# A fused attention and mixture-of-experts block on eight cores: another order of work and transfers in its head

### What does this kernel compute?

```python
def attention(x, Wq, Wk, Wv, Wo, rel_emb):          # x: 512 x 128, 16 heads of 64
    scores = einsum('bhqd,bhkd->bhqk', q, k)
    position_bias = rel_emb[rp_bucket(k_pos - q_pos)]   # constant beyond a distance of 91
    weights = softmax(scores + position_bias)
    return merge_heads(weights @ v) @ Wo

mod = (silu(c) @ wmod).reshape(8, 6, 1, -1)         # sa, ca, ga, sb, cb, gb
h = layernorm(x) * (1 + ca) + sa
x = x + ga * attention(h, ...)
h = layernorm(x) * (1 + cb) + sb
x = x + gb * (top1_of_2_experts(h) + shared_expert(h))   # each 128 -> 512 -> 128, relu
```

### What was edited?

- VectorE makes the far constants itself (four small operations before the modulated rows) in place of GpSimd, and the modulated rows are taken left half first.
- The product for the bias table, and ScalarE's exponential of it, come before the modulation; the table's store and first load come before the spreads on SyncE.
- The far rows of heads 0 and 1 are copied inside SBUF; those of the other 14 heads still go through DRAM, and are issued after pair 1's spreads.
- The first head's row maxima are sent by ScalarE's queue.
- On SyncE, the buckets come before pair 0's Q and K weights; pair 0's V and O weights come after pair 0's spreads, pair 3's weights and most of the key rows after pair 1's.
- GpSimd waits for the normalised rows before it splits weights, and splits pair 1 before pair 0's V. There are fewer filler matmuls at the start and more before the first scores.

```diff
-WARM_HEAD = (11, 3, 2, 2, 4, 3)
+WARM_HEAD = (8, 2, 4, 5, 5)
...
+        FIRST_SLOTS = 4
+
         def pair_loaded(n, part):
 
             return (w_in[n] if n > 0 or part < WV else first_vo_in), 16
 
         def pair_split(n, part):
 
-            return w_lo_pool, 1 if n == 0 and part < WV else n + 2
+            return w_lo_pool, n + 1 + (n == 0 and part >= WV) * 2 + (n > 1)
 
         def biases_in(queue, n):
...
             sp.dma_start(x[:, :].rearrange("p (t d) -> p t d", d=D), x_d).then_inc(x_in, 16)
+            sp.dma_start(buckets[:, :], consts["buckets"]).then_inc(buckets_in, 16)
             load_pair(0, 0, WV)
-            sp.dma_start(buckets[:, :], consts["buckets"]).then_inc(buckets_in, 16)
             sp.dma_start(indicator[:, :], consts["indicator"]).then_inc(indicator_in, 16)
             load_pair(1)
-            key_rows(1, 1 + FAR_ROWS, keyrows_in)
-            key_rows(0, 1, max_keys_in)
-            load_pair(0, WV)
+            key_rows(0, 1, slice(0, H), max_keys_in)
+            key_rows(1, 1 + FAR_ROWS, slice(0, FIRST_SLOTS), keyrows_in)
             load_pair(2)
-            load_pair(3)
             sp.dma_start(wmod[:, 2 * D:], ins["wmod"][:, 2 * D:]).then_inc(wmod_rest_in, 16)
-
-            def max_row_in(rows, n, h):
-                o = cols_b(n, h)
-                return sp.dma_start(op_b[M_ROW:M_ROW + 1, o:o + S].rearrange("o (t c) -> o t c", c=P),
-                                    rows[h * TPB:h * TPB + TPB, :])
 
             def max_rows_in(n):
 
                 sp.wait_ge(mrow_done, n + 1)
                 for h in range(n == 0, 2):
-                    max_row_in(max_row, n, h).then_inc(mrow_in, 16)
+                    o = cols_b(n, h)
+                    sp.dma_start(op_b[M_ROW:M_ROW + 1, o:o + S].rearrange("o (t c) -> o t c", c=P),
+                                 max_row[h * TPB:h * TPB + TPB, :]).then_inc(mrow_in, 16)
 
 
...
 
 
+            def far_rows_first(h):
+
+                o = cols_b(0, h)
+                sp.dma_start(op_b[FAR_ROW:B_ROWS, o:o + S],
+                             far_stage[h * FAR_ROWS:(h + 1) * FAR_ROWS, 0:S]).then_inc(far_in, 16)
+
+            sp.wait_ge(bias_row, 1)
+            sp.dma_start(bias_scratch, eb_row[:, :]).then_inc(bias_out, 16)
+            sp.wait_ge(far_step, 5)
+            far_rows_first(0)
+            far_rows_first(1)
+            sp.wait_ge(bias_out, 16)
+            biases_in(sp, 0)
             sp.wait_ge(qkv_hi, nth(0, 1))
             spread_a_hi(0, 0, first_spread)
-            sp.wait_ge(far_step, 8)
-            sp.dma_start(far_scratch.rearrange("(g p) c -> p g c", g=2),
-                         far_stage[:, :].rearrange("p (g c) -> p g c", g=2)).then_inc(far_out, 16)
-            sp.wait_ge(bias_row, 1)
-            sp.dma_start(bias_scratch, eb_row[:, :]).then_inc(bias_out, 16)
             spread_a_hi(0, 1, spread_a[0])
             sp.wait_ge(*lo_part_done(0, 0))
             spread_a_lo(0, 0, first_spread)
-            sp.wait_ge(far_out, 16)
-            sp.dma_start(op_b[FAR_ROW:B_ROWS, :].rearrange("p (s c) -> p s c", c=2 * S)[:, :, 0:S],
-                         far_scratch.rearrange("(s p) c -> p s c", p=FAR_ROWS)).then_inc(far_in, 16)
             sp.wait_ge(*lo_part_done(0, 1))
             spread_b_parts(0, 0, first_spread)
-            sp.wait_ge(first_mrow_done, 1)
-            max_row_in(first_max_row, 0, 0).then_inc(first_mrow_in, 16)
-            sp.wait_ge(bias_out, 16)
-            biases_in(sp, 0)
             spread_a_lo(0, 1, spread_a[0])
             spread_b_parts(0, 1, spread_b[0])
+            sp.wait_ge(far_step, 6)
+            sp.dma_start(far_scratch.rearrange("(g p) c -> p g c", g=2),
+                         far_stage[:, :].rearrange("p (g c) -> p g c", g=2)).then_inc(far_out, 16)
+            load_pair(0, WV)
             max_rows_in(0)
             spread(1)
+            sp.wait_ge(far_out, 16)
+            sp.dma_start(op_b[FAR_ROW:B_ROWS, :].rearrange("p (s c) -> p s c", c=2 * S)[:, 2:H, 0:S],
+                         far_scratch.rearrange("(s p) c -> p s c", p=FAR_ROWS)[:, 2:H, :]).then_inc(far_in, 16)
+            load_pair(3)
+            key_rows(1, 1 + FAR_ROWS, slice(FIRST_SLOTS, H), keyrows_in)
             load_pair(4)
...
-            def far_constants():
-
-                both, lo, rows = far[:, 0:2], far[:, 2:4], far[:, 4:6]
-                pool.wait_ge(far_step, 2)
-                pool.tensor_copy(far_hi[:, :], both).then_inc(far_step, 1)
-                pool.wait_ge(far_step, 3)
-                pool.tensor_tensor(lo, both, far_hi[:, :], ALU.subtract).then_inc(far_step, 1)
-                pool.tensor_scalar(rows, far_hi[:, :], part_hi, None, ALU.mult)
-                pool.wait_ge(far_step, 4)
-                pool.tensor_scalar(both, lo, part_lo, None, ALU.mult).then_inc(far_step, 1)
-                pool.wait_ge(far_step, 5)
-                pool.tensor_tensor(rows, both, rows, ALU.add).then_inc(far_step, 1)
-
...
-            pool.wait_ge(tables_in, 16)
-            far_constants()
+            pair_weights_lo(1)
             pair_weights_lo(0, WV)
-            pair_weights_lo(1)
             pair_weights_lo(2)
             lo_part(1, 1)
...
-                    if ph == 0 and half == 1:
-
-                        act.wait_ge(s["h32"], 1)
                     act.activation(hT_hi[:, HALVES[half]], psum[:, HALVES[half]], ACT.Identity,
                                    bias=mod[:, shift:shift + 1], scale=mod[:, scale:scale + 1]).then_inc(s["hi"], 1)
 
             qk_weights_hi(0)
-            act.wait_ge(mod_ready, 1)
+            act.wait_ge(rel_mm, 1)
+            act.activation(eb_row[:, :], WOUT[0:H, 0:OFFS], ACT.Exp).then_inc(bias_row, 1)
+            act.wait_ge(mod_ready, 2)
             modulate_hi(0, 0, 1)
 
...
-            act.wait_ge(rel_mm, 1)
-            act.activation(eb_row[:, :], WOUT[0:H, 0:OFFS], ACT.Exp).then_inc(bias_row, 1)
             qk_weights_hi(1)
             lo_part(0, 0)
             lo_part(0, 1)
             act.wait_ge(first_topT_done, 1)
             act.activation(first_max_row[:, :], bank[0][0:TPB, 0:P], ACT.Copy,
                            scale=-1.0 / M_SCALE).then_inc(first_mrow_done, 1)
+            act.wait_ge(first_mrow_done, 1)
+            o = cols_b(0, 0)
+            act.dma_start(op_b[M_ROW:M_ROW + 1, o:o + S].rearrange("o (t c) -> o t c", c=P),
+                          first_max_row[:, :]).then_inc(first_mrow_in, 16)
             pair_hi_part(1, 0)
...
-            def half_order(ph):
-                return (1, 0) if ph == 0 else (0, 1)
-
             def modulated_rows(ph, shift, scale):
 
-                for half in half_order(ph):
-                    if ph == 0 and half == 1:
-                        dve.wait_ge(ln[ph]["xT"], 2)
-                    else:
-                        dve.wait_ge(ln[ph]["hi"], half + 1)
+                for half in range(2):
+                    dve.wait_ge(ln[ph]["hi"], half + 1)
                     psum, cols = LN_BANKS[ph][half], HALVES[half]
                     dve.tensor_scalar(h32[:, cols], psum[:, cols], mod[:, scale:scale + 1], mod[:, shift:shift + 1],
                                       ALU.mult, ALU.add).then_inc(ln[ph]["h32"], 1)
 
             def modulated_lo(ph):
-                for i, half in enumerate(half_order(ph)):
-                    dve.wait_ge(ln[ph]["hi"], 2)
-                    dve.wait_ge(ln[ph]["h32"], i + 1)
+                for half in range(2):
+                    dve.wait_ge(ln[ph]["h32"], half + 1)
                     dve.tensor_tensor(hT_lo[:, HALVES[half]], h32[:, HALVES[half]], hT_hi[:, HALVES[half]],
...
             dve.wait_ge(mod_mm, 1)
-            dve.tensor_copy(mod[:, 0:1], MOD_BANK[:, 0:1])
-            dve.tensor_scalar(mod[:, 1:2], MOD_BANK[:, 1:2], 1.0, None, ALU.add)
-            dve.drain().then_inc(mod_ready, 1)
+            dve.tensor_copy(mod[:, 0:1], MOD_BANK[:, 0:1]).then_inc(mod_ready, 1)
+            dve.tensor_scalar(mod[:, 1:2], MOD_BANK[:, 1:2], 1.0, None, ALU.add).then_inc(mod_ready, 1)
             normalise_rows(0, (2, 3))
-            modulated_rows(0, 0, 1)
+
+            both, rows = far[:, 0:2], far[:, 4:6]
             dve.wait_ge(far_mm, 1)
             dve.tensor_tensor(far_of[:, :].rearrange("p (g h) -> p g h", g=2),
                               TURN[:, 0:H].rearrange("p (g h) -> p g h", g=2),
                               head_is.unsqueeze(1).to_broadcast([P, 2, HALF]), ALU.mult).then_inc(far_step, 1)
             dve.wait_ge(far_step, 1)
-            dve.reduce_sum(far[:, 0:2], far_of[:, :].rearrange("p (g h) -> p g h", g=2), AXX).then_inc(far_step, 1)
-            modulated_lo(0)
-            dve.wait_ge(far_step, 6)
-            dve.wait_ge(indicator_in, 16)
-            for g in range(2):
+            dve.reduce_sum(both, far_of[:, :].rearrange("p (g h) -> p g h", g=2), AXX).then_inc(far_step, 1)
+            dve.wait_ge(far_step, 2)
```

(56 more changed lines are left out.)

### What does the profiler show before the change?

How to read it: one execution, slowest core, us unless ns; L and a number is a source line. 1 busy time by engine, 2 the same in 40 slices (tenths; PEclk the granted TensorE clock), 3 DMA queues, 4 the chain that set the end, 5 groups by cost and what they waited for, 6 DMA issues and landing times.

```text
span 146.7 us, 3723 instructions; the slowest of 8 cores (144.3 to 146.7 us)
## 1 busy us (share of the span) xinstructions
PE 133.1 (91%) x1331; PEld 71.8 (49%) x1331; DVE 114.8 (78%) x240; ACT 83.3 (57%) x245; POOL 79.3 (54%) x99
## 2 busy tenths in 40 slices
PE   6989996899999999999999999976967999999982
PEld 2433431464465564656457447533735795344430
DVE  1777966988996998898898898799487948796432
ACT  4135555857675694775767667744555521375530
POOL 1515053894895696698788779548522746000000
PEclk9999999999999999999999999998799999999998
DMA  4899799958526785695813823830000000000002
GB/s 116 188 140 292 152 177 208 220 144 141 124 55 140 164 241 128 141 243 122 153 36 86 167 60 71 152 82 1 0 0 4 0 4 0 0 0 7 0 0 71
DMA packets 11346, 14.79 MB, mean 101 GB/s; under 512 B 1408, under 2 KB 7968, under 8 KB 11328
## 3 DMA queue, kind: packets, MB, share of 16 engines
q1 hardware_dynamic: 11040, 14.33, 44.8%
q10 hardware_dynamic: 288, 0.23, 0.8%
HBM read 7.69 MB, written 0.55 MB: 56 GB/s over the span
## 4 chain that ended last, share of the span: by engine, by line
PE 53%; DVE 22%; issue 7%; DMA 6%; ACT 5%; POOL 3%; SPq 1%; POOLq 1%; DVEq 0%; ACTq 0%
DVE row_max L903 10%; PE twin L1214 5%; PE twin L1225 5%; PE twin L1084 5%; DMA exp_bias<-bias_scratch 4%; DVE probs L913 4%; PE twin L1258 3%; PE twin L1306 3%; PE twin L1300 3%; PE twin L1196 3%; PE twin L1259 3%; PE twin L1260 3%; ACT probs L646 2%; ACT twin L648 2%; DVE parts L925 2%
## 5 line engine op out<-in xcount | busy, mean ns | idle before, releaser
L547 POOL TENSOR_TENSOR probs_lo<-probs 128x512 f16<-128x512 f32 x56 | 57.6, 1039 | 27.7 <-DVE probs L913 27.2
L646 ACT ACTIVATE probs<-twin 128x294 f32<-128x294 f32 (+2 forms) x96 | 26.1, 308 | 25.9 <-PE twin L1225 23.9
L913 DVE TENSOR_TENSOR probs<-twin,exp_bias 128x218 f32<-128x218 f32 (+1 forms) x64 | 27.0, 427 | 11.3 <-ACT twin L648 8.8
L903 DVE TENSOR_REDUCE row_max<-twin 128x2 f32<-128x1024 f32 x28 | 34.0, 1217 | 0.4 <-PE twin L1196 0.4
L1214 PE MATMUL twin<-op_a 128*128 128x512 f16 x64 | 24.7, 386 | 4.3 <-DVE probs L913 3.6
L1258 PE MATMUL twin<-v_hi,probs 128*128 128x65 f16 x240 | 25.5, 197 | 0.0
L1259 PE MATMUL twin<-v_lo,probs 128*128 128x64 f16 x240 | 25.3, 195 | 0.0
L648 ACT ACTIVATE twin<-twin 128x218 f32<-128x218 f32 (+1 forms) x64 | 25.3, 395 | 0.0
L1260 PE MATMUL twin<-v_hi,probs_lo 128*128 128x65 f16 x240 | 25.2, 195 | 0.0
L1225 PE MATMUL twin<-op_b 81*128 81x512 f16 x64 | 24.9, 388 | 0.0
L1258 PEld LDWEIGHTS twin<-v_hi,probs 128*128 128x128 bf16 x240 | 22.4, 99 | 4.1 <-issue 3.0
(11 more groups left out here) (161 smaller groups left out, 237.3 us busy)
## 6 DMA issues: line engine op xcount, KB each, us to landing
op_a<-parts SPq DMA_DIRECT2D x32, 128.0 KB, 2.5
exp_bias<-bias_scratch SPq DMA_DIRECT2D x8, 308.0 KB, 5.4
op_b<-parts SPq DMA_DIRECT2D x16, 128.0 KB, 2.4
w_raw<-in_w SPq DMA_DIRECT2D x7, 256.0 KB, 7.1
w_raw<-in_w SPq DMA_DIRECT2D x2, 768.0 KB, 6.6
x<-in_x SPq DMA_DIRECT2D x1, 256.0 KB, 3.6
w_raw<-in_w SPq DMA_DIRECT2D x2, 128.0 KB, 6.2
op_b<-const_keyrows SPq DMA_DIRECT2D x1, 256.0 KB, 8.8
```

What stands on the lines that cost most here:

```text
L547: pool.tensor_tensor(probs_lo[:, o:o + S], probs[:, o:o + S], probs[:, o:o + S].bitcast(BF16)[:, 1:2 * S:2], ALU.subtract).then_inc(lo_poo ...
L646: outside = act.activation(probs[:, o + a:o + b], st_bank(kt)[:, a:b], ACT.Exp)
L903: dve.reduce_max(row_max[:, t:t + TPB + 1:TPB], s_twin(n, t)[:, :].rearrange("p (h c) -> p h c", c=S), AXX).then_inc(top_done, 2)
L913: dve.tensor_tensor(probs[:, o + q0:o + q1], st_bank(kt)[:, q0:q1], exp_bias[:, g2 - c0:g2 - c0 - (q1 - q0):-1], ALU.mult).then_inc(band_d ...
```

### How long did it take before?

| | us |
|---|---|
| median of 3 runs | 149.34 |
| lowest, highest | 147.72, 149.99 |
| the profiled execution | 148.52 |
| its span, slowest core (core 7) | 146.7 |
| its spans, all cores | 144.3 to 146.7 |

### What did the forecast say?

No single engine bounds the head: TensorE, VectorE and ScalarE work in fixed order and wait for transfers SyncE issues in its own. 149.3 + 3.5 us for pair 3's late weights, head's gain included, made 152.8 us, range 149.0 to 155.5.

### Did it help?

The edit cost 5.7% of the run time.

| | before | after |
|---|---|---|
| median, 4 runs each | 148.53 us | 157.84 us |
| lowest, highest | 147.60, 149.99 | 156.21, 158.41 |
| profiled execution, its time | 148.52 | 157.57 |
| its span, slowest core | 146.7 (core 7) | 155.8 (core 5) |

Ratio 1.057, 95% interval 1.043 to 1.071: slower by 5.7%. Every core is longer; the spans are 149.8 to 155.8 us. The medians take in every execution, also those in which some cores ran at a lower clock, and the ratios leave those out.

The account below looks back on a forecast made before the run.

Parts of the forecast that it names:

- the chain of waits: Head: pair 0's late V and O weights delay GpSimd's low part, then SyncE's spreads, then pair 3's weights, which ScalarE awaits.
- a delay of 4.5 us, of which perhaps 1 us is slack: 3.5 us on the path, with the head's gain already inside it: ScalarE's conversion of pair 3 waits from 26.56 until 31 us for its weights; net cost 3.5 us.
- I give the first projections 1.0: TensorE's start: three of eleven filler matmuls go, 1.3 us of its start; first projections credited 1.0 us.
- A weight load lands after 4.8 to 7.5 us: SyncE's queue: pair 0's V and O load, put at 16.5 us, lands at about 22; pair 3's, at about 26, lands at 31.
- The wait for the first bias table: Head: VectorE's 1.64 us idle before the first bias table landed should vanish, its source row made and load issued earlier.
- the gain of 1.5 to 2 us: Head alone: bias wait and fillers saved, less about 0.8 us for later fillers and second far product: 1.5 to 2 us faster.

### Why the prediction missed the size and had the cause

The prediction was 152.8 us, range 149.0 to 155.5; measured was 157.84 us, ratio 1.057 (1.043 to 1.071). The direction and the chain of waits held; the sum was too small by 5 us.

**The main cause** is the order of loads on SyncE's queue. Pair 3's weights now leave it at 27.17 us, behind pair 1's spreads, which wait for GpSimd, which waits for pair 0's V weights. ScalarE has to convert pair 3's weights ahead of the first V (its copy of the first part of the value projection), and sat idle 5.40 us until 33.3 us. With that load alone put back among the first ones the kernel took 153.18 us, half of the loss in the ratio (1.057 to 1.029); with it alone moved late in the kernel before, 152.48 us against 149.03. The prediction had this chain, from pair 0's load over GpSimd's low part and the spreads to ScalarE, and each of its waits is in the trace; what it had wrong is their sizes.

**The step that failed: "a delay of 4.5 us, of which perhaps 1 us is slack: 3.5 us on the path, with the head's gain already inside it".** On the slowest core the term was 8.7 us, 5.2 us more, in four parts.
- The pair 3 load left at 27.17 us, not 26, 1.2 us more. GpSimd's low part of pair 1's projection, which the prediction had ending at 24.5 us, ended at 25.4.
- It landed after 6.1 us, not 5, so 1.1 us more. ScalarE converted the pair at 33.3 us, not 31.
- There was no slack on that core, 1 us more. The first V began 6.8 us later than before, as late as the conversion, and TensorE was idle for 5.75 us just before it took up the V product. In the medians of the eight cores about 1 us was made up later.
- TensorE's clock was left out, 1.9 us more. After that idle stretch it ran at a granted 0.50, the 1.2 GHz level, and a score product took 0.63 us in place of 0.38. The way from the first V to the third took 8.55 us in place of 6.62. The Trainium skill, TensorE: Matmul & The Clock Gate, section HAM oscillation — how this bites in real kernels, describes a kernel in which the wait for DMA between bursts of matmuls throttled TensorE each time, so that the next burst began slow. The trace agrees: the matmuls behind the 5.75 us of idle ran at 0.50.

**"I give the first projections 1.0": the forecast was that fewer fillers bring the first projections 1 us forward, but the head came later.** In the medians of the eight cores the first projections began at 10.9 us in place of 10.2, the first rough scores at 12.9 in place of 11.8. The two fillers right ahead of the product for the far constants had gone from there, and TensorE was idle 0.96 us before that product at 6.61 us on core 5. Six of eight cores ran at the 1.2 GHz level for a part of the time from 7 to 15 us (a mean of 0.57 on core 5), where before none did. The four and the five fillers that follow then took 1.91 and 2.34 us on that core, where four took 1.03 at the full clock. I had counted the time that the removed fillers took, 1.3 us, and not what they held up. With about the old counts of fillers (11 and 3 at the start) the full clock came back on seven cores, and the kernel took 155.58 us; its ratio, 1.047, is within the noise of 1.057, so the clock is shown to come back and the time is not shown to.

**"A weight load lands after 4.8 to 7.5 us"** was right for pair 3's weights (6.1 us) and wrong for pair 0's (2.9 us from 19.92 us), with the DMA share at 0.71 from 20 to 29 us where it had been about 1.0. Pair 0's load left 3.4 us later than forecast for all that, and landed at 22.9 us, near the 22 of the forecast. That this link came out near is luck: two errors cancelled.

**The wait for the first bias table is gone, as forecast, but was worth little.** The 1.64 us stood on the slowest core of one execution; on the other seven it was 0 to 0.70 us. With the loads, fillers and key rows all put back and the new order of work kept, the kernel took 149.21 us, ratio 0.998 (0.993 to 1.003). So the gain of 1.5 to 2 us that the prediction gave to the new order of work alone does not show; there, seven of eight cores waited 0.4 to 1.4 us for the first pair's spreads.

**Not forecast at all: the pile behind pair 1's spreads.** Far rows of 14 heads (224 KB), key rows of 12 (192 KB), two pairs of weights and a bias table are issued back to back, and then pair 1's max rows, 1 KB, needed at once. With pair 3's load and the fillers put back, they took 6.04 us to land on the slowest core, TensorE waited 2.0 us, and its clock fell again there; on the seven other cores the wait was 0.4 to 2.3 us. With the key rows too among the first loads no core waited for them: 150.45 us came down to 149.21, ratios 1.008 to 0.998. In the changed kernel itself the longer stall hid it: pair 1's max rows leave only at 34.95 us, 4 us behind the last of the pile, and no core waits for them. The DMA engines were full while the wait lasted, with a share of 1.09 from 28 to 34.5 us on that core. The Trainium skill, DMA: Bandwidth & Descriptors, section Queues, rings and completion order, says that each DMA engine takes the descriptors of a queue in the order of its ring. The 6.04 us of the small transfer behind the bulk fit that; no trace here shows the rings themselves.

Put back step by step, the ratio goes 1.057, 1.029 (pair 3's load), 1.021 (fillers), 1.008 (pair 0's V and O), 0.998 (key rows). Together these four account for the whole loss. The first step is clear of the intervals, and so is the way from 1.021 to 0.998; the intervals of each later step and the one before it overlap, and the order of putting back was not varied, so how the second half of the loss divides is not shown. Whether the far rows' copy inside SBUF or the max rows on ScalarE's queue gain or lose by themselves was not tried.

### What carries over to other kernels?

When loads are moved back in a queue that also waits on semaphores, follow each one to its first reader in the engines' program order, and ask which wait now holds the queue: here a load crossed two waits and became the longest one. Ask behind every new stall of TensorE what the clock may add, and take no filler away without asking what idle time it leaves. Put small urgent transfers ahead of bulk where the order allows it, or the bulk earlier; here moving the bulk to the first loads took the wait away, and another queue was not tried. After a stall is mended look again, since it may have hidden the next.

### What did the runs show of the hardware that was not expected?

- TensorE's clock fell on some cores and not on others after waits of the same size. A wait of 2.0 us, at the end of 6.5 us in which the engine was busy for 4.21, was followed by a granted clock of 0.62 over the next 4.5 us. In the same execution a wait of 2.3 us left another core at 1.00, and with pair 0's loads put back too a wait of 2.95 us did. In the head of the changed kernel a gap of 0.96 us on core 5 was followed by 0.57 from 7.8 to 15 us, and one of 0.39 us on core 4 by 1.00; with the old filler counts and pair 3's load put back, a core with a gap of 0.80 us kept 1.00. So the length of the last gap alone did not decide it here.
- A transfer of 1 KB took 6.04 us to land behind about 1.2 MB on its queue. In the kernel before, other transfers into the same tensor landed after 2.3 to 2.4 us between 26 and 36 us.
- A single issue on SyncE took 1.88 us (pair 3's weights at 27.17 us) where the other weight loads of that core up to 41 us took 0.42 to 0.51.
